# Queries and keys on partitions in another order: four strided key reads in place of eight of neighbouring partitions

## The chip, the core and the metric

One core of a Trainium2 chip runs the kernel. The metric is the device time of one execution in microseconds (us). The profile is that of one execution on the same core.

## What is computed

A layer with attention and a mixture of experts over 4096 tokens of width 256. The attention is unusual: it goes over the 16 heads of one token, not over tokens.

```python
Q = (x @ Wq.T).reshape(b, s, h, hd)          # h = 16 heads, hd = 16
K = (x @ Wk.T).reshape(b, s, h, hd)
V = (x @ Wv.T).reshape(b, s, h, hd)
scores = jnp.einsum('bshd,bstd->bsht', Q, K) / math.sqrt(hd)
attn = jax.nn.softmax(scores, axis=-1)
out = jnp.einsum('bsht,bstd->bshd', attn, V).reshape(b, s, dm)
return out @ Wfc.T
...
x = _layernorm(x + _L0_attn_ref(...), axis=-1)
x = _layernorm(x + _L0_ffn_ref(...), axis=-1)   # 32 experts, top 4 of 2 groups, and a shared expert
```

## The kernel before

The 4096 tokens go in eight chunks of 512 (CH = 8, CT = 512). A loop of 12 stages (CH + 4) runs on every engine; in stage s the engines work on chunk s (projection), s - 1 (scores and softmax), s - 2 (weighing the values), s - 3 (output projection, layer norm, gates) and s - 4 (shared expert, ranks, scatter of token rows to the experts' regions). After it come the padding of the regions, the experts (from about 400 us on) and the last layer norm.

For one chunk the projection `project` leaves queries, keys and values transposed, features on partitions and tokens in columns. ScalarE copies them to SBUF (`evacuate`), and SP writes them to DRAM as `[8 slots t, 256 features, 64 groups g]` (`write_slots`, line 266; `write_v`, line 274). A feature is (d, h), d being one of 16 dims and h one of 16 heads. SP then reads them back in another arrangement: `read_q` (line 284) and `read_k` (line 291) put (t, d) on the 128 partitions and (h, g) in the 1024 columns. A block of 1024 columns of Q2 or K2 holds only some of the slots, the rest of the partitions in it are zero (set once at the start). Q2 has 2 blocks (QB = 2: slots 0 to 3, slots 4 to 7), K2 has 4 (KB = 4: slot t goes to block t % 4). So a matmul over all 128 partitions gives, for one g, the scores of 8 tokens at once: a query block and a key block share exactly one slot.

`score` (TensorE, line 641) waits for the queries (semaphore q_rd), the keys (k_rd), and for VectorE to have taken the scores before. It makes 128 matmuls of 128x32 by 128x64 for a chunk, in two halves; `weigh` makes the other 128 for the chunk before it, right behind. Both show under line 623, the line of the helper `mm`. So from chunk 1 on a group "x256" in TensorE's timeline is the score block of one chunk and the weighing of the one before.

The order on TensorE in a stage is: `score` (s - 1), `weigh` (s - 2), `out_project` (s - 3), `shared_down` and `count_picks` (s - 4), `project` (s), `turn` and `gates` (s - 3). In stage 1 `project` comes first. All DMAs of these stages except the scatter are issued by SP, in one order written out by hand: for stage s `write_o` (s - 2), `read_v` (s - 1), `read_o` and `load_x` (s - 2), then for chunk s the query write, the key write, `read_q`, `read_k`, `write_v`, and the load of xT for chunk s + 2. SP waits where a function says so, and everything behind it waits with it: `read_k` waits for both key writes to have landed, `read_v` for the four value writes. GpSimd issues the scatter (`scatter_rows`, line 442), 16 indirect DMAs for a chunk, from stage 4 on.

Of the kernel before, what the change touches and what calls it, by code (L numbers as in the profile page):

```python
# [18 lines left out]
HD = DM // NH  # L19
# [10 lines left out]
SLOT = 8  # L30
GRP = CT // SLOT
QB, KB = 2, 4
# [24 lines left out]
def build(nc, xT, x, wqkv, wfc, wr, rbias, wsgu, wsd, wgu, wd, out):  # L57
    xs = nc.dram_tensor("expert_rows", [XROWS, ROW], F32).ap()
    z = nc.dram_tensor("pick_rows", [TOPK * NTOK, DM], F32).ap()
    q_slots = nc.dram_tensor("q_slots", [CH, SLOT, DM, GRP], F32).ap()  # L60
    k_slots = nc.dram_tensor("k_slots", [CH, SLOT, DM, GRP], F32).ap()
# [3 lines left out]
    with ExitStack() as ctx:  # L65
# [6 lines left out]
        def sem(name):  # L72
            return ctx.enter_context(nc.semaphore(name))

        def over(tensor, at, *shape):
            size = 1
            for n in shape:
                size *= n
            part = tensor[:, at:at + size]
            if len(shape) == 2:  # L80
                return part.rearrange("p (a b) -> p a b", a=shape[0])
            if len(shape) == 3:
                return part.rearrange("p (a b c) -> p a b c", a=shape[0], b=shape[1])
            return part
# [23 lines left out]
        Q2 = over(wgu_sb, 0, QB * NH * GRP)  # L108
        K2 = over(wgu_sb, 2048, KB * NH * GRP)
# [104 lines left out]
        S = {name: sem(name) for name in SEMS}  # L214
# [34 lines left out]
        def _(sp):  # L249
# [28 lines left out]
            def read_q(n):  # L278
                sp.wait_ge(S["q_wr"], 32 * (n + 1))
                if n:  # L280
                    sp.wait_ge(S["s_ready"], 2 * n)
                rows = q_slots[n].rearrange("t (d h) g -> (t d) (h g)", d=HD)
                for half in range(QB):
                    sp.dma_start(Q2[half * 64:(half + 1) * 64, half * 1024:(half + 1) * 1024],
                                 rows[half * 64:(half + 1) * 64, :]).then_inc(S["q_rd"], 16)

            def read_k(n):
                sp.wait_ge(S["k_wr"], 32 * (n + 1))
                rows = k_slots[n].rearrange("t (d h) g -> (t d) (h g)", d=HD)
                for t in range(SLOT):  # L290
                    sp.dma_start(K2[t * HD:(t + 1) * HD, (t % KB) * 1024:(t % KB + 1) * 1024],
                                 rows[t * HD:(t + 1) * HD, :]).then_inc(S["k_rd"], 16)

            def read_v(n):
                sp.wait_ge(S["v_wr"], 64 * (n + 1))
# [26 lines left out]
            for s in range(CH + 2):  # L322
                a, p, q = s, s - 1, s - 2
                if s == CH:
                    sp.wait_ge(S["v_wr"], 64 * CH)
                    sp.wait_ge(S["proj_ready"], 6 * CH)
                    sp.dma_start(wd_sb[:, 0:WD_EARLY * DM], wd[:, 0:WD_EARLY * DM]).then_inc(S["big_w"], 16)
                    sp.wait_ge(S["s_ready"], 2 * CH)
                    width = GU_EARLY * KC * 2 * EI
                    sp.dma_start(wgu_sb[:, 0:width], wgu[:, 0:width]).then_inc(S["big_w"], 16)  # L330
                if chunk(q):
                    write_o(q)
                if chunk(p):
                    read_v(p)
                if chunk(q):
                    read_o(q)
                    load_x(q)
                if chunk(a):
                    write_slots(q_slots, QT, a, 2, S["q_wr"])
                    write_slots(k_slots, KT, a, 4, S["k_wr"])  # L340
                    read_q(a)
                    read_k(a)
                    write_v(a)
                    if chunk(a + 2):
                        load_xT(a + 2)
            sp.wait_ge(S["o_ready"], 2 * CH)
            sp.wait_ge(S["o_rd"], 32 * CH)
            half = (GU_EARLY + 10) * KC * 2 * EI
# [270 lines left out]
        def _(pe):  # L619
            pe.wait_ge(S["qkv_w"], 16)  # L620

            def mm(dst, lhsT, rhs, k, n):
                return pe.matmul(dst, lhsT, rhs, start=(k == 0), stop=(k == n - 1))  # L623
# [16 lines left out]

            def score(p):
                pe.wait_ge(S["q_rd"], 32 * (p + 1))
                pe.wait_ge(S["k_rd"], 128 * (p + 1))
                if p >= 1:
                    pe.wait_ge(S["qk_shift"], 2 * p)
                if p >= 3:
                    pe.wait_ge(S["hs_ready"], 2 * (p - 2) - 1)
                for hf in range(HALF):
                    for i in range(SUP):
                        for c in range(4):  # L650
                            g = c * 2 * SUP + hf * SUP + i
                            last = mm(banks[2 + hf][32 * c:32 * (c + 1), i * 64:(i + 1) * 64],
                                      q_cols[:, :, g], k_cols[:, :, g], 0, 1)
                    last.then_inc(S["s_ready"], 1)
# [90 lines left out]
            for s in range(CH + 4):  # L745
                a, p, q, b, e = s, s - 1, s - 2, s - 3, s - 4
                if s == 1:
                    pe.wait_ge(S["consts"], NCONST)
                    pe.wait_ge(S["small_w"], NSMALL)
                if s == 1:  # L750
                    project(a)
                if chunk(p):
                    score(p)
                if chunk(q):
                    weigh(q)
                if chunk(b):
                    out_project(b)
                if chunk(e):
                    shared_down(e)
                    count_picks(e)  # L760
                if chunk(a) and s != 1:
                    project(a)
                if chunk(b):
                    turn(b)
                    gates(b)
# [473 lines left out]
```

## Time and profile before

| | us |
|---|---|
| median of 3 runs | 742.94 (737.55 to 743.82) |
| the profiled execution | 743.21 |
| its span, first to last instruction | 741.6 |

| engine | busy us | share of the span |
|---|---|---|
| TensorE | 607.5 | 82% |
| VectorE | 377.1 | 51% |
| GpSimd | 342.0 | 46% |
| ScalarE | 227.8 | 31% |

In the rows of the profile PE is TensorE's matmuls, PEld its weight loads, DVE is VectorE, ACT ScalarE, POOL GpSimd, SP SyncE; a q behind the name (SPq) is an engine's sequencer, which issues DMAs and waits. Times are from the start of the span. A busy share is an average over stages with different limits, so it tells little about one edit; what counts is which wait ends last at the place of the edit.

### The profile page before, as it was taken

The numbers are of one execution on the slowest core, as the hardware profiler recorded it, in microseconds if no ns is written. First come the engines' busy times: TensorE is split into PE (matmuls) and PEld (weight loads), VectorE is DVE, ScalarE is ACT, GpSimd is POOL, SyncE is SP. The second block draws the span as 40 slices with busy tenths as digits, with TensorE's granted clock in tenths as the row PEclk, the third lists the DMA queues.
The fourth block names the chain that finished last, engine by engine and source line by source line (L and its number), as shares of the span: only waits on it lengthen the run. The fifth ranks groups of instructions, "written<-read, shape, count | busy, mean of one in ns | idle before, by whom it ended". The sixth has DMA issues, their size and how long they took to land.

```text
span 741.6 us, 15309 instructions
## 1 busy us (share of the span) xinstructions
PE 607.5 (82%) x4508; PEld 439.5 (59%) x4509; DVE 377.1 (51%) x1216; ACT 227.8 (31%) x422; POOL 342.0 (46%) x346
## 2 busy tenths in 40 slices
PE   6863999999999979787600999999989989994994
PEld 2451667675757566655400776766767767662873
DVE  2250658584848484565610344544454445442674
ACT  2221224242424231421200344343443433331134
POOL 4051304747474747465473245454455454553121
PEclk9977999999999996877855899999999999997997
DMA  6959474939393994753164344444444444444995
GB/s 231 222 130 223 143 178 119 273 102 293 110 268 113 280 366 160 273 229 144 66 225 148 102 131 128 139 127 136 124 129 133 135 135 136 137 129 151 413 412 205
DMA packets 124955, 135.33 MB, mean 182 GB/s; under 512 B 77288, under 2 KB 105967, under 8 KB 124272
## 3 DMA queue, kind: packets, MB, share of 16 engines
q1 hardware_dynamic: 105424, 92.95, 43.3%
q0 software_dynamic: 13248, 35.72, 12.7%
q10 hardware_dynamic: 6240, 6.09, 2.4%
q8 instruction: 27, 0.44, 0.3%
q14 instruction: 16, 0.13, 0.1%
HBM read 74.79 MB, written 60.96 MB: 183 GB/s over the span
## 4 chain that ended last, share of the span: by engine, by line
PE 54%; DMA 16%; issue 10%; DVE 7%; SPq 6%; ACT 3%; POOL 2%; POOLq 2%; DVEq 0%; ACTq 0%
PE bank L623 48%; DMA prod<-expert_rows 5%; DMA wgu_sb<-pick_rows 4%; DMA pick_rows<-prod,ids 3%; PE bank L782 3%; SPq L370 2%; SPq L372 1%; PE bank L819 1%; ACT prod L541 1%; DMA q_slots<-wd_sb 1%; SPq L389 1%; POOLq L242 1%; DVE meta L1122 1%; POOL expert_rows L442 1%; DMA k_slots<-wd_sb 1%
## 5 line engine op out<-in xcount | busy, mean ns | idle before, releaser
L464 POOL DMA_INDIRECT pick_rows<-prod,ids x136 | 132.3, 973 | 145.7 <-ACT prod L582 122.2
L442 POOL DMA_INDIRECT expert_rows<-stage,pos x128 | 127.2, 994 | 65.7 <-issue 38.4
L623 PE MATMUL bank<-wgu_sb,prod 128*128 x544 | 145.0, 390 | 13.4 <-issue 8.3
L623 PEld LDWEIGHTS bank<-wgu_sb,prod 128*128 128x128 f32 x544 | 94.1, 193 | 28.7 <-issue 21.1
L433 POOL TENSOR_SCALAR wgu_sb<-wgu_sb,t_mask 128x512 f32<-128x512 f32 x32 | 49.8, 1565 | 118.7 <-DVE wgu_sb L921 118.7
L623 PE MATMUL bank<-wd_sb,wqkv_sb 128*128 128x512 f32 x192 | 86.5, 608 | 7.9 <-DMA wqkv_sb<-in_wqkv 6.3
L623 PE MATMUL bank<-wgu_sb 128*32 128x64 f32 x2048 | 62.5, 296 | 22.5 <-issue 13.4
L1144 DVE COPY prod<-bank 128x256 f32<-128x256 f32 x68 | 28.9, 424 | 101.2 <-PE bank L819 101.2
L782 PE MATMUL bank<-ident,prod 128*128 128x128 f32 x272 | 44.0, 286 | 41.6 <-DMA prod<-expert_rows 41.0
L623 PEld LDWEIGHTS bank<-wgu_sb 128*32 128x32 f32 x2048 | 59.9, 137 | 29.1 <-issue 29.1
L623 PE MATMUL bank<-wd_sb,prod 128*128 x272 | 73.4, 392 | 0.7 <-DVE prod L1144 0.7
L623 PEld LDWEIGHTS bank<-wd_sb,wqkv_sb 128*128 128x128 f32 x192 | 36.6, 194 | 52.4 <-issue 44.7
L782 PEld LDWEIGHTS bank<-ident,prod 128*128 128x128 f32 x272 | 32.1, 145 | 58.6 <-DMA prod<-expert_rows 36.6
L623 PE MATMUL bank<-prod,wsgu_sb 128*128 128x512 f32 x128 | 66.6, 681 | 0.0
L590 ACT ACTIVATE prod<-bank 128x256 f32<-128x256 f32 x68 | 26.1, 383 | 111.4 <-PE bank L623 111.4
L623 PEld LDWEIGHTS bank<-wd_sb,prod 128*128 128x128 f32 x272 | 46.1, 189 | 20.0 <-issue 11.8
L576 ACT ACTIVATE prod<-bank 128x512 f32<-128x512 f32 x68 | 40.4, 595 | 49.9 <-PE bank L782 49.3
L582 ACT ACTIVATE prod<-bank 128x512 f32<-128x512 f32 x68 | 40.6, 597 | 43.9 <-PE bank L623 41.5
L623 PEld LDWEIGHTS bank<-prod,wsgu_sb 128*128 128x128 f32 x128 | 27.5, 221 | 32.8 <-issue 32.8
L1122 DVE COPY meta<-prod 128x4 f32<-128x4 f32 x68 | 21.6, 317 | 43.8 <-DMA prod<-expert_rows 34.3
L1138 DVE SCALAR_TENSOR_TENSOR prod<-prod,meta,bank 128x128 f32<-128x128 f32 x136 | 41.2, 345 | 2.4
L1130 DVE SCALAR_TENSOR_TENSOR prod<-prod,bank 128x256 f32<-128x256 f32 x68 | 28.6, 421 | 24.4 <-ACT prod L590 23.7
(136 smaller groups left out, 779.9 us busy)
## 6 DMA issues: line engine op xcount, KB each, us to landing
prod<-expert_rows SPq DMA_DIRECT2D x136, 132.0 KB
wgu_sb<-pick_rows SPq DMA_DIRECT2D x32, 512.0 KB, 14.5
wgu_sb<-in_wgu SPq DMA_DIRECT2D x2, 2560.0 KB, 15.1
wd_sb<-in_xT SPq DMA_DIRECT2D x8, 512.0 KB
q_slots<-wd_sb SPq DMA_DIRECT2D x16, 256.0 KB, 4.5
k_slots<-wd_sb SPq DMA_DIRECT2D x16, 256.0 KB
wgu_sb<-q_slots SPq DMA_DIRECT2D x16, 256.0 KB, 4.4
wgu_sb<-k_slots SPq DMA_DIRECT2D x64, 64.0 KB
```

The costliest lines, as they stand in the source:

```text
L433: pool.tensor_scalar(PTx[:, hf, :, t2 * NH:(t2 + 1) * NH], PT[:, hf, :].rearrange("p (i m) -> p i m", m=NH), t2_mask[:, t2:t2 + 1], None, ...
L442: pool.indirect_dma_start(xs, bass.IndirectOffsetOnAxis(ap=pos[:, i, k:k + 1], axis=0), stage[:, i, k, :], None, bounds_check=XROWS - 1, o ...
L464: pool.indirect_dma_start(z, bass.IndirectOffsetOnAxis(ap=ids[par][:, j:j + 1], axis=0), y_sb[par][:, j, :], None, bounds_check=TOPK * NTO ...
L576: act.activation(xtT[par][:, :], banks[2][:, :], ACT.Copy).then_inc(S["cX_copied"], 1)
L582: act.activation(y_sb[par][:, :, :], banks[6 + par][:, :], ACT.Copy)\
L590: act.activation(cth[par][:, :, :], banks[par][:, :].rearrange("p (j f) -> p j f", j=2)[:, :, 0:EI], ACT.Tanh, scale=0.5).then_inc(S["cth_ ...
L623: return pe.matmul(dst, lhsT, rhs, start=(k == 0), stop=(k == n - 1))
L782: last = pe.transpose(banks[2][:, c:c + P], xt[par][:, j, k * P:(k + 1) * P], ident[:, :])
L1122: dve.tensor_copy(meta[par][:, :, :], xt[par][:, :, ID:ID + 2]).then_inc(S["cmeta"], 1)
L1130: dve.scalar_tensor_tensor(out=cgth[:, :, :], in0=cth[par][:, :, :], scalar=1.0, in1=g_u[:, :, 0:EI], op0=ALU.add, op1=ALU.mult)\
L1138: dve.scalar_tensor_tensor(out=ch[:, j, :], in0=cgth[:, j, :], scalar=meta[par][:, j, 1:2], in1=g_u[:, j, EI:2 * EI], op0=ALU.mult, op1=AL ...
L1144: dve.tensor_copy(chT[:, :], banks[3][:, 0:2 * P]).then_inc(S["chT_copied"], 1)
```

## The change

The slot t, 0 to 7, is split in two: t = 4 j + c. Before, partition 16 t + d holds slot t, dim d. After, partition 64 j + 4 d + c does. The queries of half j still fill the 64 partitions from 64 j on, by one read of 64 rows. The keys of slots c and 4 + c, which share a block of columns, lie on every fourth partition from c on, 32 of them, and one read brings both. So there are four key reads of 128 KB for a chunk where there were eight of 64 KB, and `score` waits for 64 where it waited for 128. Writes, values, matmuls and everything else stay.

```diff
 def read_q(n):
-                rows = q_slots[n].rearrange("t (d h) g -> (t d) (h g)", d=HD)
+                rows = q_slots[n].rearrange("(j c) (d h) g -> j d c (h g)", j=QB, d=HD)
                 for half in range(QB):
-                    sp.dma_start(Q2[half * 64:(half + 1) * 64, half * 1024:(half + 1) * 1024],
-                                 rows[half * 64:(half + 1) * 64, :]).then_inc(S["q_rd"], 16)
+                    sp.dma_start(Q2[half * 64:(half + 1) * 64, half * 1024:(half + 1) * 1024], rows[half])\
+                        .then_inc(S["q_rd"], 16)
 
 def read_k(n):
                 sp.wait_ge(S["k_wr"], 32 * (n + 1))
-                rows = k_slots[n].rearrange("t (d h) g -> (t d) (h g)", d=HD)
-                for t in range(SLOT):
-                    sp.dma_start(K2[t * HD:(t + 1) * HD, (t % KB) * 1024:(t % KB + 1) * 1024],
-                                 rows[t * HD:(t + 1) * HD, :]).then_inc(S["k_rd"], 16)
+                rows = k_slots[n].rearrange("(j c) (d h) g -> c j d (h g)", j=QB, d=HD)
+                for c in range(KB):
+                    sp.dma_start(K2[c::KB, c * 1024:(c + 1) * 1024], rows[c]).then_inc(S["k_rd"], 16)
...
 def score(p):
                 pe.wait_ge(S["q_rd"], 32 * (p + 1))
-                pe.wait_ge(S["k_rd"], 128 * (p + 1))
+                pe.wait_ge(S["k_rd"], 64 * (p + 1))
```

## Rows read from the trace of the kernel before

**Rows 1.** The page: span; TensorE's busy time, share of the span, instructions.

```profile
span 741.6 us, 15309 instructions
...
PE 607.5 (82%) x4508; PEld 439.5 (59%) x4509; DVE 377.1 (51%) x1216; ACT 227.8 (31%) x422; POOL 342.0 (46%) x346
```

**Rows 2.** The page: chain of work that ended last, shares by engine, by line.

```profile
PE 54%; DMA 16%; issue 10%; DVE 7%; SPq 6%; ACT 3%; POOL 2%; POOLq 2%; DVEq 0%; ACTq 0%
PE bank L623 48%; DMA prod<-expert_rows 5%; DMA wgu_sb<-pick_rows 4%; DMA pick_rows<-prod,ids 3%; PE bank L782 3%; SPq L370 2%; SPq L372 1%; PE bank L819 1%; ACT prod L541 1%; DMA q_slots<-wd_sb 1%; SPq L389 1%; POOLq L242 1%; DVE meta L1122 1%; POOL expert_rows L442 1%; DMA k_slots<-wd_sb 1%
```

**Rows 3.** The chain in order of time, 30 to 80: start, us, what.

```profile
39.88 2.87 DMA wgu_sb<-k_slots
...
70.58 2.57 issue
```

**Rows 4.** TensorE's timeline, chunks 1 to 7: start, duration, line, operation, [idle before].

```profile
42.84 7.77 PE L623 MATMUL bank<-wgu_sb 128*32 128x64 f32 x256 [9.04 <-DMA wgu_sb<-k_slots]
...
73.15 7.75 PE L623 MATMUL bank<-wgu_sb 128*32 128x64 f32 x256 [11.94 <-issue]
...
106.96 7.75 PE L623 MATMUL bank<-wgu_sb 128*32 128x64 f32 x256
...
144.00 7.76 PE L623 MATMUL bank<-wgu_sb 128*32 128x64 f32 x256
...
182.75 7.76 PE L623 MATMUL bank<-wgu_sb 128*32 128x64 f32 x256
...
219.80 7.76 PE L623 MATMUL bank<-wgu_sb 128*32 128x64 f32 x256
...
256.84 5.18 PE L623 MATMUL bank<-wgu_sb 128*32 128x64 f32 x161
```

**Rows 5.** SP's timeline: the key reads of chunks 0 to 7.

```profile
19.84 3.58 SPq L291 DMA_DIRECT2D wgu_sb<-k_slots  x8
...
36.72 3.58 SPq L291 DMA_DIRECT2D wgu_sb<-k_slots  x8
...
67.41 3.95 SPq L291 DMA_DIRECT2D wgu_sb<-k_slots  x8
...
97.39 3.57 SPq L291 DMA_DIRECT2D wgu_sb<-k_slots  x8
...
134.93 3.58 SPq L291 DMA_DIRECT2D wgu_sb<-k_slots  x8
...
175.52 3.60 SPq L291 DMA_DIRECT2D wgu_sb<-k_slots  x8
...
211.73 3.57 SPq L291 DMA_DIRECT2D wgu_sb<-k_slots  x8
...
247.84 3.58 SPq L291 DMA_DIRECT2D wgu_sb<-k_slots  x8
```

**Rows 6.** SP's timeline: value read of chunk 0, query write of chunk 1.

```profile
27.47 1.71 SPq L300 DMA_DIRECT2D wgu_sb<-v_slots  x4
29.23 1.05 SPq L266 DMA_DIRECT2D q_slots<-wd_sb  x2
```

**Rows 7.** SP's own waits: total us, times, longest us.

```profile
SPq L300 <- DMA v_slots<-wd_sb: 1.3, 1, 1.3
```

**Rows 8.** DMA issues: times issued, KB each, median us from issue to landing.

```profile
wgu_sb<-k_slots SPq DMA_DIRECT2D x64, 64.0 KB
...
o_slots<-wgu_sb SPq DMA_DIRECT2D x8, 512.0 KB, 3.4
```

**Rows 9.** Busy time by stretch; the last three are TensorE's granted clock, DMA share, GB/s.

```profile
686.00:694.00 8.00, 8.00 (x31) 6.59 (x30) 3.46 (x5) 0.00 (x0) 0.00 (x0) 0.77 1.02 402
38.00:48.00 10.00, 5.16 (x171) 5.19 (x173) 4.55 (x8) 1.25 (x2) 5.12 (x4) 0.50 0.74 165
```

**Rows 10.** DMA queues from 135 to 145: packets, MB, share of 16 engines.

```profile
q0 software_dynamic: 363, 1.03, 27.1%
```

**Rows 11.** VectorE's timeline at the first scores of chunk 7.

```profile
262.00 0.68 DVE L905 TENSOR_REDUCE smax<-bank 128x32 f32<-128x512 f32 x1
```

## The prediction

> **What bounds the kernel now.** I read the page first. Its span is 741.6 us, and TensorE is the engine most of the chain of work that ended last stands on, 54%, with DMA 16% behind it [rows 1, 2]. The DRAM writes of queries and keys hold about 1% each of that chain, and the key reads are too small to be listed, so the question is not how much these DMAs move but whether one of them ends a wait of TensorE. Second I followed the chain in order of time: at chunk 1 the last of the eight key reads, started at 39.88, lands 2.87 us later, and the scores start at once at 42.84; at chunk 2 the queries land at 70.58 and TensorE stands still 2.57 us more, up to the time when the last key read lands [rows 3, 4]. Third, TensorE's timeline gives the start of the eight score blocks, and SP's timeline the start of the eight groups of key reads [rows 4, 5]. The reader is to see how long each group of reads has until its score block begins. From chunk 1 a group takes 36.72 to 42.75, that is 6.03 us: seven issues ahead of the last (3.16) and 2.87 for the last to land. Taking 6.03 for all, keys are there at 103.4, 141.0, 181.6, 217.8 and 253.9 for chunks 3 to 7, and the scores start at 106.96, 144.00, 182.75, 219.80 and 256.84: slack of 3.6, 3.0, 1.2, 2.0 and 3.0 us. From chunk 3 on TensorE's own work is the bound and the keys are hidden by 1 to 4 us; at chunks 1 and 2 they are the bound.
>
> **The change, part by part.**
>
> *Arithmetic.* The same 128 rows are contracted, in another order, by the same 256 matmuls for each stage; 0 us. The wait for 64 in place of 128 is the same wait, four landings of 16.
>
> *Query reads.* Two reads of 64 rows as before. The source is now walked as 16 dims x 4 groups, 4 KB apiece. Both outermost counts, 16 and 64, can be shared out over 16 DMA engines. Price 0; if the jumps cost something it is 0.3 us at most, as the keys land later than the queries do, by 2.6 us at chunk 2 [rows 3].
>
> *Key reads, issue.* Four in place of eight of 0.45 us (3.58 for eight [rows 5]). The first part of a gain is certain: the last read starts after three issues of about 0.5 (the four value reads take 1.71 [rows 6]), 1.5 us in, not 3.16 in. That is 1.7 us earlier, and the same 1.7 for what SP queues behind.
>
> *Key reads, transfer.* Here lies the choice. Each read is now 128 KB. In SBUF it is 32 rows (every fourth partition), but in DRAM it is 2 halves x 16 dims x 4 KB, and the 2 can't be merged with the 16, as the halves lie four token slots apart. No transfer in the trace has an outermost count below 16. What the trace does show is how they behave when it is 16 or more: 512 KB in 128 rows lands in 3.4 us [rows 8], where one DMA engine by itself, at 402 GB/s over 16 = 25.1 GB/s each [rows 9], would need 21 us. So rows are dealt out over the engines. The open question is by which count. A cut that keeps the two sides paired without looking into the inner dims can only go along both outermost counts, here 2 and 32, and so into two pieces. I bound it from both sides. If all 16 engines still take part, the transfer is as cheap as now. If two do, and the same two for all four reads, 512 KB go through 2 x 25.1 GB/s: 10.4 us of pure transfer. I take the second, since the first needs a cut along an inner dim on one side only.
>
> The Trainium skill (DMA: Bandwidth & Descriptors, in Why a DMA increments its semaphore by 16 and not by 1) says this outright: the number of DMA engines is the largest up to 16 that divides both sides' outermost counts, and for SP's DMAs it is the lowest-numbered ones. By that rule the sum would be the one I take, by a free choice of engines the first rival's; no run here shows it yet.
>
> *The sum.* Landing of a single 64 KB read is 2.87, of which 0.16 is its one 4 KB row per engine (4 KB at 25.1 GB/s); 2.7 is fixed. With two engines a group takes 2.7 + 10.4 = 13.1 us where it took 6.03: 7.1 later. The four issues (2 us) are hidden below it.
> - Chunks 0 and 1. Behind the chunk 0 keys SP issues the value write, which runs on all engines, so also behind the keys on the two. The value read waits for that write (1.3 us [rows 7]) and starts at 27.47 [rows 6], 1.6 after the keys landed (19.84 + 6.03). So it now starts 7.1 later, and behind it on SP stand the query and key writes of chunk 1 (29.23 on), and their reads. With 7.1 of its own, chunk 1's scores start 14.2 later.
> - Chunk 2: nothing hides it, 7.1.
> - Chunk 3: keys are issued 24.2 after the previous scores start (97.39 - 73.15); 24.2 + 13.1 = 37.3, where the period was 33.8: 3.5.
> - Chunks 4 to 7: GpSimd scatters expert rows at the same time, and its queue holds 27.1% of the DMA engines' time in that stretch [rows 10]. That leaves 73%: 10.4 / 0.73 = 14.2, a group is 16.9. From the scores before to the issue it is 28.0, 31.5, 29.0, 28.0; with 16.9 the periods are 44.9, 48.4, 45.9, 44.9, where they were 37.0, 38.75, 37.05, 37.0: 7.9, 9.7, 8.9, 7.9, sum 34.4.
> - At the end of chunk 7, VectorE takes up the scores at 262.00 [rows 11], about 1.3 after their first half ended (half of 7.76 past 256.84); a stall gives that back: -1.3.
>
> Sum: 14.2 + 7.1 + 3.5 + 34.4 - 1.3 = +57.9. The profiled execution's time is 743.21 (1.6 around its span), the median of the runs 742.94, 0.3 less, which changes nothing: 743 + 57.9, about 801 us. TensorE's clock drops to its lower level in such stalls, but the scores run as long at it: 7.77 from 42.84, in a stretch with 0.50 granted, 7.76 at full clock [rows 4, 9]. If a low stretch reaches further, it costs up to 2 us a stage.
>
> Bounds: with no contention from the scatters, four times 3.8 less, 786. With every second turn on the two engines going to the scatters, a group is 2.7 + 20.8, four times 6.6 more, 827. Chunk 0's delay may come through in part only, -7.
>
> **Rivals.**
> - *All 16 engines take part.* What the change says comes true. At chunks 1 and 2, which wait for keys, 1.7 each: -3.4, and up to 1.7 more where SP's queue is ahead of chunk 1: 738 to 740. For it: rows are spread widely in every transfer seen. Against: each of those had outermost counts that 16 divides. This is the case on the other side, and it is decided by one thing, whether the count of 2 limits the engines; even then the gain is under 1%, since the keys of chunks 3 to 7 are hidden.
> - *Two engines for each read, but another pair each time.* Then 64 KB per engine, 2.6 us; the last read, issued 1.5 in, lands at 1.5 + 2.7 + 2.6 = 6.8, 0.8 later than now. Two waits and no more: 745. For it: nothing in the trace fixes which engines are chosen. Against: a queue that is always the same would start at the same place.
> - *Stall hidden in part.* Two engines, and the transfer overlaps with slack that I counted as none (chunk 0's, the scatters' turns): 775 to 786. It is inside the range of the likeliest.
>
> The Trainium skill (SBUF — State Buffer, Door 1: The DMA port swizzle) has partitions reach 16 ports, four neighbours on one; 16 neighbours reach four ports and every fourth partition all 16, which speaks for the change. The nearest row is the 2.87 of the last key read, almost all of it time that is the same for any read, so little is left to win by it.
>
> **How the numbers follow.** Two engines, the same ones: 0.82. All 16: 0.11. Pairs in turn: 0.05. Something else: 0.02. The time is that of the first, 801. Its own range, from no contention and a chunk 0 delay that half comes through up to full alternation, is 772 to 826, and holds it 97 times in 100; 0.82 x 0.97 is 0.80, so this is the range. Within 1% of before, which is about what a measurement can tell from no change: all 16 and pairs in turn, 0.15; faster by over 1% 0.02; slower 0.83.
>
> **What would show it.** Right: idle time of TensorE in front of every score block, ended by the key reads, 7 to 10 us each from chunk 4; a group of key reads that takes 13 to 17 us from first issue to the scores; DMA engines at some 2 of 16 busy in the tail of it; periods of the score blocks of 45 to 48 us, where they were 37 to 39; key reads with a real share of the chain; everything after the attention stages as long as before. Wrong: scores of chunk 1 starting before 42.8 would show all 16 engines. A DMA share that stays near full in these stretches, with the delay there, would mean a slow port or memory pattern, not few engines. If the stalls are 7 us in chunks 4 to 7 too, the scatters' term is mis-sized; if the score period stays at 37, the whole step fails.

## The result and the profile after

The changed kernel takes 788.49 us (median, 783.83 to 792.52) where the kernel before takes 742.64: a ratio of 1.0633 [1.0593, 1.0672], slower. The profiled execution took 784.67, with a span of 783.1, 41.5 above the span of before [rows 1].

| | before | after |
|---|---|---|
| median us | 742.64 | 788.49 |
| span of the profiled execution | 741.6 | 783.1 |
| TensorE busy us | 607.5 | 603.0 |
| key reads: issued, KB each | 64, 64 | 32, 128 |
| DMA packets | 124955 | 123995 |

TensorE, VectorE, ScalarE and GpSimd do the same work as before. What grew is TensorE's idle time in front of each score block. TensorE's timeline of the changed kernel, all eight score blocks (start, duration, line, operation, [idle before]); the answer to [rows 4]. The profile names the key reads as what ended the idle time at chunks 0 and 1; at the later ones it says "issue", that is nothing it can show, so there the keys are read from the timing and from the experiments:

```profile
33.07 4.20 PE L622 MATMUL bank<-wgu_sb 128*32 128x64 f32 x128 [3.42 <-DMA wgu_sb<-k_slots]
...
56.55 7.75 PE L622 MATMUL bank<-wgu_sb 128*32 128x64 f32 x256 [19.29 <-DMA wgu_sb<-k_slots]
...
94.71 8.02 PE L622 MATMUL bank<-wgu_sb 128*32 128x64 f32 x256 [19.78 <-issue]
...
133.80 7.76 PE L622 MATMUL bank<-wgu_sb 128*32 128x64 f32 x256 [5.21 <-issue]
...
177.81 7.75 PE L622 MATMUL bank<-wgu_sb 128*32 128x64 f32 x256 [5.21 <-issue]
...
221.70 7.76 PE L622 MATMUL bank<-wgu_sb 128*32 128x64 f32 x256 [5.07 <-issue]
...
265.45 7.77 PE L622 MATMUL bank<-wgu_sb 128*32 128x64 f32 x256 [4.94 <-issue]
...
309.83 7.75 PE L622 MATMUL bank<-wgu_sb 128*32 128x64 f32 x256 [7.25 <-issue]
```

SP's timeline, the key reads of the changed kernel and the value writes behind some of them; the answer to [rows 5]:

```profile
43.26 2.11 SPq L291 DMA_DIRECT2D wgu_sb<-k_slots  x4
...
81.39 2.12 SPq L291 DMA_DIRECT2D wgu_sb<-k_slots  x4
83.55 8.34 SPq L274 DMA_DIRECT2D v_slots<-wd_sb  x4
...
120.43 2.12 SPq L291 DMA_DIRECT2D wgu_sb<-k_slots  x4
...
161.14 2.14 SPq L291 DMA_DIRECT2D wgu_sb<-k_slots  x4
163.32 11.63 SPq L274 DMA_DIRECT2D v_slots<-wd_sb  x4
...
205.05 2.12 SPq L291 DMA_DIRECT2D wgu_sb<-k_slots  x4
...
248.96 2.12 SPq L291 DMA_DIRECT2D wgu_sb<-k_slots  x4
...
292.99 2.12 SPq L291 DMA_DIRECT2D wgu_sb<-k_slots  x4
```

Subtract the start of a group of key reads from the start of its score block. From first issue to scores it is 13.3 us at chunks 1 to 3 (56.55 - 43.26, 94.71 - 81.39, 133.80 - 120.43 = 13.37), and 16.7, 16.7, 16.5, 16.8 at chunks 4 to 7. Before it was 6.1 and 5.7 at the two chunks that waited. The issue itself is short, 2.1 us in place of 3.6, so the time is in the transfer. The chain of the changed kernel in order of time (start, us, what) shows that at chunk 1; the last of the four reads lands 11.57 after its issue, where it was 2.87 [rows 3]:

```profile
43.26 0.52 SPq L291
...
44.89 11.57 DMA wgu_sb<-k_slots
56.46 0.09 issue
56.55 2.24 PE bank L622 x64
```

How many DMA engines carry the reads can be seen in two ways. First, the DMA view of the changed kernel from 50 to 56, in 40 slices (busy tenths, then GB/s), in the middle of chunk 1's key reads:

```profile
DMA  1111110111011111111199959992111110101101
GB/s 55 55 55 55 55 55 27 55 55 55 27 55 55 55 55 55 55 55 55 67 253 302 304 150 292 305 272 77 55 55 55 55 55 27 27 27 55 27 27 55
```

The hump in the middle is the last two value writes, on the other engines. Outside it about one tenth of the 16 engines is busy. A slice is 0.15 us, in which one 4 KB row is 27 GB/s and two are 55; the mean of the 19 slices before the hump is 52 GB/s, that is two engines at 26 GB/s each. Second, the packets. The data rows are the same in both kernels, 128 of 4 KB a chunk, so the 960 packets by which the totals differ, all of them under 512 bytes, are those that a DMA leaves beside its data. With 16 for each of the 64 old key reads, 1024, there are 64 left for the 32 new ones, two each. These are the lines of the two pages, before and after:

```profile
DMA packets 124955, 135.33 MB, mean 182 GB/s; under 512 B 77288, under 2 KB 105967, under 8 KB 124272
```

```profile
DMA packets 123995, 135.33 MB, mean 173 GB/s; under 512 B 76328, under 2 KB 105007, under 8 KB 123312
```

### The profile page after: what moved, and what is told of

Read it like the earlier page. It is cut to its first block, busy times and chain, and to the rows that moved or that the text cites. A ratio compares the mean times of both kernels' runs of the same rounds, so it can differ in the third digit from the quotient of the medians.

```text
span 783.1 us, 15277 instructions
## 1 busy us (share of the span) xinstructions
PE 603.0 (77%) x4508; PEld 436.7 (56%) x4509; DVE 377.7 (48%) x1216; ACT 227.2 (29%) x422; POOL 341.1 (44%) x346
## 2 busy tenths in 40 slices
DMA packets 123995, 135.33 MB, mean 173 GB/s; under 512 B 76328, under 2 KB 105007, under 8 KB 123312
## 4 chain that ended last, share of the span: by engine, by line
PE 54%; DMA 14%; issue 14%; SPq 6%; DVE 5%; ACT 3%; POOL 2%; POOLq 1%; ACTq 0%; DVEq 0%
PE bank L622 48%; DMA prod<-expert_rows 4%; PE bank L781 3%; DMA wgu_sb<-pick_rows 3%; DMA pick_rows<-prod,ids 3%; SPq L369 2%; DMA wgu_sb<-k_slots 1%; PE bank L818 1%; SPq L371 1%; SPq L274 1%; ACT prod L540 1%; DMA k_slots<-wd_sb 1%; DMA q_slots<-wd_sb 1%; POOLq L242 1%; DMA v_slots<-wd_sb 1%
## 5 line engine op out<-in xcount | busy, mean ns | idle before, releaser
L622 PE MATMUL bank<-wgu_sb,prod 128*128 x544 | 145.3, 391 | 13.1 <-issue 7.4
L581 ACT ACTIVATE prod<-bank 128x512 f32<-128x512 f32 x68 | 40.6, 597 | 43.9 <-PE bank L622 41.5
L904 DVE TENSOR_REDUCE smax<-bank 128x32 f32<-128x512 f32 x16 | 10.8, 672 | 84.0 <-PE bank L622 84.0
L498 ACT ACTIVATE wgu_sb<-wgu_sb 128x512 f32<-128x512 f32 x16 | 10.2, 636 | 116.3 <-DVE wgu_sb L906 116.3
```

Source lines behind the costliest of these rows:

```text
L581: act.activation(y_sb[par][:, :, :], banks[6 + par][:, :], ACT.Copy)\
L904: dve.tensor_reduce(smax[:, hf, :], score_view(hf), AX, ALU.max).then_inc(S["smax"], 1)
```

## Experiments

Each ratio is to executions of the kernel before that were taken beside that run: their median was 741.6 for the first four experiments and 737.0 for the last two. Differences of 1% between runs of the two groups are therefore not read.

**Eight strided reads.** The same arrangement on partitions, each read cut at the half j, so that both sides have 16 rows.

```diff
-                for c in range(KB):
-                    sp.dma_start(K2[c::KB, c * 1024:(c + 1) * 1024], rows[c]).then_inc(S["k_rd"], 16)
+                for j in range(QB):
+                    for c in range(KB):
+                        sp.dma_start(K2[j * 64 + c:(j + 1) * 64:KB, c * 1024:(c + 1) * 1024], rows[c, j])\
+                            .then_inc(S["k_rd"], 16)
...
-                pe.wait_ge(S["k_rd"], 64 * (p + 1))
+                pe.wait_ge(S["k_rd"], 128 * (p + 1))
```

> The changed kernel with each key read cut in two at the half j: eight reads of 16 rows, on every fourth partition, so both sides have an outermost count of 16. Same order on partitions, same query reads. Theory (an outermost count of 2 confines a read to two DMA engines): the key group goes back from 13.3 us to about 6 us, the stalls of 5 to 7 us in front of the scores of chunks 3 to 7 vanish, and the time is that of before, 742 (737 to 746). Rival (writing to every fourth partition, or reading queries in 16 x 4 jumps, is what costs): still slow, over 770.

Measured: 746.6, ratio 1.006 [1.0021, 1.0099], just above the 737 to 746 that were expected. The loss of the change is gone but for a tenth, and neither every fourth partition nor the query reads in jumps cause it. For the small rest there is a likely cause. In this kernel's timeline the reads of chunk 1 are:

```profile
39.12 4.91 SPq L292 DMA_DIRECT2D wgu_sb<-k_slots  x8
```

and TensorE's scores start 6.55 later:

```profile
45.67 7.77 PE L624 MATMUL bank<-wgu_sb 128*32 128x64 f32 x256 [11.36 <-DMA wgu_sb<-k_slots]
```

Eight issues take 4.91 in place of 3.58, 0.61 each where it was 0.45: SP needs 0.16 longer for a read of rows that touch in DRAM into every fourth partition. From the first key reads on, that delays what SP issues behind them: the reads of chunk 1 start 2.4 later than before (39.12 against 36.72), and the scores of chunk 1 start 2.8 later. The group itself is only 0.4 longer (6.55 against 6.12), since the last read lands 2.14 after its issue and not 2.87. So part of what the prediction took as fixed, 2.7 of the 2.87, isn't fixed. Whether the spread over the partitions or the larger distance between the issues makes the landing shorter was not separated. That the issue time is the whole of the 0.6% is not shown either.

**Halves as neighbours in DRAM.** Four reads of 128 KB stay, but slots c and 4 + c lie side by side, so the source is one piece of 32 rows.

```diff
-                rows = k_slots[n].rearrange("(j c) (d h) g -> c j d (h g)", j=QB, d=HD)
+                rows = k_slots[n].rearrange("(c j) (d h) g -> c (j d) (h g)", j=QB, d=HD)
...
-                    act.activation(dst[:, j % 2, :], banks[j % 2][:, :], ACT.Copy).then_inc(S["evac"], 1)
+                    if j < 2:
+                        act.activation(dst[:, j % 2, :], banks[j % 2][:, :], ACT.Copy).then_inc(S["evac"], 1)
+                    else:
+                        act.activation(dst[:, j % 2, :].rearrange("p (c j g) -> p j c g", c=KB, j=QB),
+                                       banks[j % 2][:, :].rearrange("p (j c g) -> p j c g", c=KB, j=QB),
+                                       ACT.Copy).then_inc(S["evac"], 1)
```

> The changed kernel with the keys stored in DRAM so that slots c and 4 + c are neighbours (ScalarE's copy of the keys changes the order of the groups of 64 columns, the write is as before). The four reads of 128 KB stay, every fourth partition, but the source is 32 rows in one piece, so both outermost counts are 32. Theory: all 16 DMA engines, the last key lands about 4.3 us after the first issue, 1.7 less than before; chunks 1 and 2 gain 1.7 each, the rest is hidden: 739, that is 3.4 below before, and 50 below the changed kernel. Rival (128 KB in one read is slow by itself, or four reads are worse than eight): 760 or more. Rival (the copy in another order costs ScalarE time that projection waits for): each copy over 0.60 us, and a time above before.

Measured: 737.12, ratio to before 0.9925 [0.9887, 0.9963]. It is the fastest of all, about 51 below the changed kernel, from an edit of the DRAM order alone. ScalarE's copies stay at 0.60. SP's timeline and TensorE's, chunk 1, of this kernel:

```profile
36.29 2.40 SPq L291 DMA_DIRECT2D wgu_sb<-k_slots  x4
```

```profile
41.05 8.20 PE L627 MATMUL bank<-wgu_sb 128*32 128x64 f32 x256 [7.11 <-DMA wgu_sb<-k_slots]
```

The group takes 4.76, not 4.3, as the four issues cost 0.60 each, not 0.5; that is 1.4 less than before's 6.12. The scores of chunk 1 start 1.8 earlier than before and those of chunk 2 3.6 earlier. But from chunk 3 on the lead is only 1.9 (105.08 against 106.96): at the lower clock TensorE takes 8.81 in place of 7.11 for one group of matmuls in between, and half of the gain is gone. What the 0.8% has beyond that is not placed: behind the last scores the time differs from one execution to the next (see below). So larger reads into every fourth partition are worth something once they use all the engines, about 2 us up to the last scores.

**Half of each.** Two column blocks as in the changed kernel, two by reads of 16 rows.

```diff
-                for c in range(KB):
+                for c in range(2):
                     sp.dma_start(K2[c::KB, c * 1024:(c + 1) * 1024], rows[c]).then_inc(S["k_rd"], 16)
+                for c in range(2, KB):
+                    for j in range(QB):
+                        sp.dma_start(K2[j * 64 + c:(j + 1) * 64:KB, c * 1024:(c + 1) * 1024], rows[c, j])\
+                            .then_inc(S["k_rd"], 16)
...
-                pe.wait_ge(S["k_rd"], 64 * (p + 1))
+                pe.wait_ge(S["k_rd"], 96 * (p + 1))
```

> Dose: of the four column blocks, two are read as in the changed kernel (outermost count 2), two by two reads of 16 rows each. Theory (bytes on the two DMA engines set the time): 256 KB through two engines are 5.2 us, so a key group takes about 8.2 us where nothing else runs, against 6.0 and 13.3, and about 9.8 beside the scatters. Chunks 1 and 2 wait 2.2 longer each, chunk 0 passes 2 on, chunks 4 to 7 lose what goes beyond their slack, 1 to 2.5 each: 750 to 757. Rival (a fixed price for each read of this form): half of the whole loss, about 765.

Measured: 754.55, ratio 1.0189 [1.0123, 1.0256], as the theory had it. The group at chunk 1 takes 9.4 (38.66 to 48.03), a good us over the 8.2 that was expected; half way between 6.1 and 13.3 would be 9.7. So the group times fit bytes on two engines and a fixed price for each read alike, and this run doesn't tell them apart. From here to the full change the loss more than doubles, from 13 to 46 us, because here slack still hides most of the delay at chunks 3 to 7. The experiment after the next tells the two apart.

**Two queues.** Two of the four reads are issued by ScalarE, in each stage behind its copies of x1T.

```diff
-                for c in range(KB):
+                for c in range(2):
                     sp.dma_start(K2[c::KB, c * 1024:(c + 1) * 1024], rows[c]).then_inc(S["k_rd"], 16)
...
+            def read_k_act(n):
+                act.wait_ge(S["k_wr"], 32 * (n + 1))
+                if n:
+                    act.wait_ge(S["s_ready"], 2 * n)
+                rows = k_slots[n].rearrange("(j c) (d h) g -> c j d (h g)", j=QB, d=HD)
+                for c in range(2, KB):
+                    act.dma_start(K2[c::KB, c * 1024:(c + 1) * 1024], rows[c]).then_inc(S["k_rd"], 16)
```

> The changed kernel with two of the four key reads issued by ScalarE in place of SP, so the reads stand in two queues. Theory (two and the same two DMA engines, whoever issues): the group still needs 10.4 us of transfer, 13.3 us from first issue to scores, and the time stays within 5 us of the changed kernel, 784 to 793. Rival (the limit is one queue of SP, or each queue has engines of its own): two queues halve it, groups of about 8 us, 755 or less.

Measured: 785.1, ratio 1.0591 [1.0524, 1.0659], like the changed kernel. In its trace both queues start at chunk 1 at the same time, and the scores come 13.4 later, at 56.65. The issues:

```profile
43.21 1.27 SPq L291 DMA_DIRECT2D wgu_sb<-k_slots  x2
43.22 1.00 ACTq L541 DMA_DIRECT2D wgu_sb<-k_slots  x2
```

Four reads in two queues on the same two engines give just that. Had ScalarE's queue engines of its own, half of the bytes would be on each pair, and the group shorter by some 5 us.

**The same bytes in eight reads.** Each read of the changed kernel is cut along its columns.

```diff
                 for c in range(KB):
-                    sp.dma_start(K2[c::KB, c * 1024:(c + 1) * 1024], rows[c]).then_inc(S["k_rd"], 16)
+                    for m in range(2):
+                        at = c * 1024 + m * 512
+                        sp.dma_start(K2[c::KB, at:at + 512], rows[c, :, :, m * 512:(m + 1) * 512])\
+                            .then_inc(S["k_rd"], 16)
...
-                pe.wait_ge(S["k_rd"], 64 * (p + 1))
+                pe.wait_ge(S["k_rd"], 128 * (p + 1))
```

> The changed kernel with each key read cut in two along the columns: eight reads of 64 KB, rows of 2 KB, all with the outermost count of 2 on the DRAM side. Theory (two engines, and the bytes on them set the time): the same 256 KB an engine, so groups of 13.3 us, up to 15 if rows of 2 KB move worse than rows of 4 KB, and 784 to 795. Rival (a price for each read of this form, about 1.8 us beyond a plain one): twice as many reads, groups of about 20 us, 820 or more. The DMA packets of the profile also tell: a read on two engines should leave two packets of 4 bytes, so 64 reads leave 128, and the total is 123995 + 64 + 1024 = 125083.

Measured: 785.28, ratio 1.0621 [1.0536, 1.0707]; groups of 13.4 at chunks 1 to 3. Twice as many reads of the slow form cost nothing more, so the price is in the bytes. The packets on the page are one off the forecast of 125083, and that one lies in the queue of the instructions, not in SP's or ScalarE's. In SP's queue the kernel with halves and the one with half of each fit as well: with halves as neighbours 512 packets fewer than before (16 for each of 32 reads), with half of each 480 fewer (2 for each of 16, 16 for each of 32).

```profile
DMA packets 125084, 135.33 MB, mean 172 GB/s; under 512 B 76393, under 2 KB 105072, under 8 KB 124401
```

**Scatter after the keys.** GpSimd's scatter waits until the stage's keys have landed.

```diff
                 if chunk(e):
+                    if chunk(s):
+                        pool.wait_ge(S["k_rd"], 64 * (s + 1))
                     scatter_rows(e)
```

> The changed kernel with GpSimd's scatter of stages 4 to 7 held back until that stage's keys have landed. Theory (the scatters take turns on the two engines and stretch 10.4 to about 13.8 us): the key group of chunks 4 to 7 falls from 16.7 to 13.3 us, 3.4 each, so up to 13 us less where nothing else is hit: 772 to 780; less, if the scatter now runs beside the next stage's value and query transfers, and the offset from the scores to the key reads grows from 27.3 towards 31. Rival (the longer groups of chunks 4 to 7 have another cause): groups stay at 16.7, no gain.

Measured: 803.92, ratio 1.0873 [1.0785, 1.096]. The mechanism held and the time went the other way. The groups of chunks 4 to 7 are now 13.1 to 13.4 us (at chunk 5 from 208.08 to 221.28), like those without a scatter, so the scatters are what stretched them to 16.7. But GpSimd works in order, and the wait holds back the scatters and all that stands behind them. Its waits in this kernel (us in total, times, longest):

```profile
POOL expert_rows L441 <- DMA wgu_sb<-k_slots: 86.1, 4, 25.2
```

The scatters now run in the next stage, beside what prepares its keys. ScalarE, also in order, waits for them before it fills the buffers that they read, and only then copies the next queries and keys out: the first of these copies starts 24.5 us after the scores (197.53 - 173.06), where it was 18.0. From the previous scores to the next key reads it is now 35.0 us (173.06 to 208.08) in place of 27.3. In each of three stages 3.4 us are won and 7.7 lost, and behind the last scores TensorE waits 13.67 for VectorE where it was 3.37, another 10.

## Why the prediction was right, and where its sum was off

The forecast, slower by way of two DMA engines, came true, with 801 for a measured 788.5: +57.9 forecast, +45.9 by the medians, +41.5 by the profiled executions, which the following terms are read from. The mechanism was right; two terms of the sum were not. Point by point.

- *Two engines, the same two.* Shown: the rate of 52 GB/s, the 960 packets, the recovery with both outermost counts at 16 or 32, and the two queues that don't help. The rivals with all 16 engines (740) and with pairs in turn (745) fall. The third, a stall hidden in part (775 to 786), is near by its time, but not by the two causes it names: chunks 0 and 1 lost 13.7 of the 14.2, and the groups beside the scatters took what was forecast. By the rule of the Trainium skill (DMA: Bandwidth & Descriptors, Why a DMA increments its semaphore by 16 and not by 1) two was the number to expect for counts of 2 and 32, and the lowest-numbered two for every read; the trace agrees on the number, with 52 GB/s and two 4-byte packets a read, and on their being the same ones, with 13.3 us for the group; which two they are it doesn't show.
- *Transfer.* 13.1 was forecast, 13.3 measured. Beside the scatters 16.9 forecast, 16.5 to 16.8 measured, and 13.1 to 13.4 with the scatters out of the way.
- *Issue.* The four reads of the change take 0.5 each on SP (2.1 for four), as forecast. The expectation for the halves as neighbours took 0.5 over for its reads, and there it was wrong: on 16 engines it is 0.60.
- *The signs named.* A group of 13 to 17 us and one tenth of the DMA engines busy were seen. The idle time from chunk 4 on was 4.9 to 7.3 us where 7 to 10 were named, the periods 43.8 to 44.4 where 45 to 48 were, and the part after the attention stages was not as long as before. The lower end of the range, 772, does not follow from the bounds given with it, 786 less at most 7.
- *Chunk by chunk.* How much later the scores start than before, added at each chunk:

| chunk | forecast | measured |
|---|---|---|
| 0 and 1 | 14.2 | 13.7 |
| 2 | 7.1 | 7.9 |
| 3 | 3.5 | 5.3 |
| 4 | 7.9 | 7.0 |
| 5 | 9.7 | 5.1 |
| 6 | 8.9 | 6.7 |
| 7 | 7.9 | 7.3 |
| after | -1.3 | -11.5 |
| sum | 57.9 | 41.5 |

- *Mis-sized: the way to the key reads.* I held the time from the scores before to the first key read at its old values, 28.0, 31.5, 29.0 and 28.0 for chunks 4 to 7. Measured are 27.3, 27.2, 27.3, 27.5 (161.14 - 133.80 and so on). This is the first term that was off, 7 us in all. In the longer stages the key writes are less crowded by other DMAs: at chunk 5 they start 23.8 after the scores before in both kernels, but were issued in 3.55 us before and in 1.03 now, and the key reads behind them start 4.3 earlier. At chunk 3 it is the other way: the writes start 20.5 after the scores in both, their issue takes 2.36 in place of 0.99, and the key reads start 1.5 later. What crowds them there stays open.
- *Missed: the part after the last scores.* This is the second term, and the larger. I priced it at -1.3, and it gave back 11.5 (741.6 - 256.84 = 484.8 before, 783.1 - 309.83 = 473.3 after). The stretch from the last chunk's scores to the last rank matmul is where most of it lies. Of the kernel before and of the changed one, the busy time by stretch; the last three columns are the granted clock, the DMA share and GB/s:

```profile
256.84:365.00 108.16, 89.68 (x753) 66.05 (x752) 68.99 (x242) 29.92 (x53) 61.20 (x59) 0.81 0.60 217
```

```profile
309.83:408.00 98.17, 81.55 (x740) 61.66 (x741) 64.62 (x227) 26.95 (x48) 56.91 (x55) 0.86 0.65 232
```

The second window stops 0.6 short of the same point (408.58); to there it is 98.75 us, with 82.1 busy. The same work, but TensorE is granted 0.86 of its clock in place of 0.81, and is busy for 82 in place of 90 us. In that stretch it idles 3 to 4 us in every stage in both kernels, and in or behind most of these gaps the granted clock falls to 0.50, its lower level, and comes back some us later. Which matmuls fall into such a stretch differs: behind one gap of 2.22 us, the same in both, it was 0.50 before (328 to 330) and 1.00 after (376 to 378). The other kernels bear it out: where this stretch was granted 0.81 (the one with halves as neighbours) it lasts 108.1, where it was granted 0.86 (half of each) 100.0:

```profile
271.95:372.00 100.05, 83.43 (x752) 63.03 (x752) 66.69 (x235) 27.59 (x48) 56.88 (x55) 0.86 0.64 231
```

1.8 of the 11.5 are VectorE's lateness at chunk 7 (forecast 1.3): from the score block's start to the output projection it was 9.46 and is 7.69. Some 7.7 are where the low stretches fell, and 2 lie in the experts' part and stay open. The low stretches need not fall so in each execution, so these 7.7 are in part the luck of the profiled execution and not an effect of the change. The ten times of the changed kernel lie in two groups, 783.8 to 786.6 and 790.4 to 792.5, with 0.892 to 0.903 of the clock granted over the whole span in the lower group and 0.888 to 0.892 in the upper; the profiled one is of the lower. The kernel with two queues was caught in the upper: its profiled execution took 790.47, the other four 784.4 to 785.2, and in this stretch it was granted 0.81:

```profile
307.73:412.75 105.02, 88.51 (x748) 65.35 (x749) 64.62 (x228) 29.05 (x51) 57.51 (x55) 0.81 0.60 218
```

That is 6.3 longer than the changed kernel's 98.75, about the distance of the two groups. That this holds for the changed kernel too is likely; its only profile is of the lower group.
- *The clock in the stalls* cost nothing that moves the scores: they take 7.75 to 8.02 at every chunk. It did lengthen other work. The last group of matmuls in front of the scores of chunks 3 to 7 took 7.11 before, but for one of 8.81; in the changed kernel it takes 8.65 to 8.81 at chunks 4 to 6 and 7.11 at the other two. That group ends before the keys have landed, so it shortens the idle time and not the stage.

## What to carry to other kernels

When a DMA is made larger by joining pieces that don't touch in DRAM, look at the outermost count of both sides, not at the bytes: a leading dimension of 2 leaves two of 16 engines at work, and 512 KB took 13.3 us where they had taken 6. Let the pieces touch, if need be by writing them in another order, and the same four reads gain 0.8% [0.4%, 1.1%] where they lost 6%. And before a wait is put in to keep two transfers apart, read what is queued behind it on its engine; here it cost more than the collision.

## What was not expected of the hardware

- SP spends 0.60 to 0.61 us to issue a read of one DRAM piece into every fourth partition, against 0.45 for neighbouring partitions and 0.50 for the read on two engines. For the eight-read kernel this is the likely source of its 0.6%.
- SP stands still behind two busy engines. The four value writes, behind the key reads, take 8.34 us to issue at chunk 2 and 11.63 at chunk 4, where four took 2.1 to 2.5 before, though the DMA engines are busy for only 0.30 of the time meanwhile (88 to 94). At chunks 2 to 7 SP is done with them before its next wait ends; whether a kernel with less slack on SP would pay was not tried.
